# Attention: softmax denominators by a DMA chain, and TensorE's products interleaved

**Trace summary.** How to read it: one execution, slowest core, us unless ns; L and a number is a source line. 1 busy time by engine, 2 the same in 40 slices (tenths; PEclk the granted TensorE clock), 3 DMA queues, 4 the chain that set the end, 5 groups by cost and what they waited for, 6 DMA issues and landing times. The chain is left out here.

```text
span 3466.2 us, 49610 instructions
## 1 busy us (share of the span) xinstructions
PE 2728.9 (79%) x13814; PEld 1401.5 (40%) x13814; DVE 2209.8 (64%) x5103; ACT 1179.6 (34%) x1589; POOL 1259.3 (36%) x1338
## 2 busy tenths in 40 slices
PE   5888885278888728999999999999986774777776
PEld 4555553233333302333334343333334553444444
DVE  7899996678888657666556565656633884323232
ACT  5211112633333303555444444444452221211121
POOL 0566661034434313111111111111102775666666
PEclk6899996589999958999999999999998887878787
DMA  5100003200000034443343433333302212888886
GB/s 182 35 18 18 21 18 130 112 4 0 0 0 0 14 65 83 76 71 62 63 70 66 76 62 63 62 63 62 56 1 46 67 67 68 179 169 173 172 177 126
DMA packets 199318, 242.56 MB, mean 70 GB/s; under 512 B 29325, under 2 KB 138125, under 8 KB 198672
## 3 DMA queue, kind: packets, MB, share of 16 engines
q1 hardware_dynamic: 164368, 176.63, 22.7%
q0 software_dynamic: 34816, 64.17, 10.2%
HBM read 166.40 MB, written 76.69 MB: 70 GB/s over the span
## 5 line engine op out<-in xcount | busy, mean ns | idle before, releaser
L1181 DVE TENSOR_REDUCE att_mx<-att_pm 128x1 f32<-128x512 f32 x1024 | 639.7, 683 | 231.1 <-PE att_pm L1351 225.9
L1249 ACT ACTIVATE att_pT<-att_pex 128x1024 f32<-128x1024 f32 x512 | 520.4, 1025 | 498.8 <-PE att_pex L1377 497.1
L1214 POOL TENSOR_TENSOR att_prt<-att_qf,att_prt 128x512 bf16<-128x512 f32 x64 | 73.9, 1155 | 1006.3 <-ACT att_prt L1242 1006.3
L1351 PE MATMUL att_pm<-att_ks,att_qs 96*128 96x512 bf16 x1024 | 370.0, 402 | 82.3 <-DVE att_mx L1181 55.2
L339 PE MATMUL ssm_y<-ssm_kv,ssm_strip 128*128 128x320 f32 x1280 | 373.4, 442 | 64.7 <-DVEq L386 36.9
L1377 PE MATMUL att_pex<-att_qs,att_ks 99*128 99x512 bf16 x1024 | 312.9, 388 | 10.4 <-ACT att_pT L1249 7.4
L339 PEld LDWEIGHTS ssm_y<-ssm_kv,ssm_strip 128*128 128x128 f32 x1280 | 235.3, 191 | 202.6 <-issue 93.5
L1364 PE MATMUL att_pav<-att_pT,att_va 128*32 128x512 f32 x2048 | 255.2, 617 | 17.7 <-issue 17.7
L372 DVE TENSOR_REDUCE qT<-ssm_terms 128x1024 f32 (+1 forms) x128 | 257.0, 2009 | 0.0
L1351 PEld LDWEIGHTS att_pm<-att_ks,att_qs 96*128 96x128 bf16 x1024 | 92.1, 99 | 397.9 <-DVE att_mx L1181 255.2
L1742 POOL DMA_INDIRECT out<-moe_y,moe_iy x128 | 204.4, 1597 | 57.0 <-issue 56.1
(11 more groups left out here) (269 smaller groups left out, 4624.3 us busy)
## 6 DMA issues: line engine op xcount, KB each, us to landing
qk_parts<-att_prt SPq DMA_DIRECT2D x64, 384.0 KB, 2.5
att_qs<-qk_parts SPq DMA_DIRECT2D x192, 128.0 KB, 4.3
att_ks<-qk_parts SPq DMA_DIRECT2D x192, 128.0 KB, 7.3
moe_wu<-in_L_ffn_w_up SPq DMA_DIRECT2D x64, 256.0 KB, 3.3
tin_xin<-in_x SPq DMA_DIRECT2D x16, 512.0 KB, 3.5
tin_cin<-in_ctx SPq DMA_DIRECT2D x16, 512.0 KB, 4.3
ssm_strip<-kpad SPq DMA_DIRECT2D x32, 256.0 KB, 3.1
tout_xin<-in_x SPq DMA_DIRECT2D x16, 512.0 KB, 3.5
```

What stands on the lines that cost most here:

```text
L1181: nc.vector.tensor_reduce(mx[:, c:c + 1], pm[c % 2][:, :], AX.X, ALU.max).then_inc(S["mx_out"], 1)
L1249: nc.scalar.activation(pT[:, u % 2, h, :, :], pex[h % 2][:, :, :], ACT.Exp, scale=SCALE).then_inc(S["ex_out"], 1)
L1351: nc.tensor.matmul(pm[c % 2][:, :], qs[0:KS, s, j, q * P:(q + 1) * P], ks[0:KS, s, j, :], start=True, stop=True).then_inc(S["mx_mm"], 1)
```

**Starting point.**

| quantity | before |
|---|---|
| time, median of three runs (lowest to highest) | 3466.16 us (3462.96 to 3467.45) |
| time of the profiled execution | 3467.93 us |
| its span | 3466.2 us |
| mean granted TensorE clock | 0.883 of full speed |
| busy share: PE / DVE / ACT / POOL | 79% / 64% / 34% / 36% |
| DMA traffic | 242.56 MB |
| row maxima L1181, DVE, x1024 | 639.7 us busy, 231.1 us idle before |
| exponentials L1249, ACT, x512 | 520.4 us busy, 498.8 us idle before |

**Reference program.**

```python
q = split_heads(einsum('bsf,of->bso', q_in, Wq) + bq)
k = split_heads(einsum('bsf,of->bso', k_in, Wk) + bk)
v = split_heads(einsum('bsf,of->bso', v_in, Wv) + bv)
attn = softmax(einsum('bhqd,bhkd->bhqk', q, k) / 16.0, axis=-1)
out = einsum('bhqk,bhkd->bhqd', attn, v)
out = einsum('bsf,of->bso', merge_heads(out), Wo) + bo
```

**Change tried.** The denominators, which come out of `av` as a 17th row per head, are no longer picked and spread by TensorE. GpSimd stores each `av` result to DRAM (`g`), loads the denominators as a compact tile and the numerators as 256 rows (`d`), VectorE takes the reciprocals (`t`), GpSimd stores them (`s`), loads them repeated 16 times into the tile that held the normalised inputs (`u`), and multiplies (`r`). The output projection (`y`) then contracts 256 rows instead of the 512 padded ones. A consumer of a TensorE result gets its own letter (`o`, `a`, `Q`, `K`, `w`) and stands a step or more later than the matmul. The value's bias is folded into the output bias in the weight stage, and ScalarE, not VectorE, copies the values out of PSUM. In `mixed` TensorE alternates single score tiles with single exponential tiles, and half an `av` comes after every second step.

```diff
-    SIDE = {0: ("l0", "v0"), 1: ("v1",), 2: ("t0",), 3: ("r0",), 4: ("r1",), 5: ("r2",), 6: ("r3",), 7: ("y0", "n0"), 8: ("y1",),
-            9: ("q0",), 11: ("q1",), 13: ("k0",), 15: ("k1",)}
-    BATCH = {"l": -1, "t": -1, "r": -1, "y": -1, "v": 1, "n": 2, "q": 2, "k": 2}
...
+    SIDE = {0: ("l0", "v0"), 1: ("o0", "a0"), 2: ("v1", "g3", "n0"), 3: ("a1",), 4: ("q0", "d0"), 5: ("Q0",), 7: ("q1",), 8: ("Q1", "t0"),
+            9: ("s0",), 10: ("k0",), 11: ("K0",), 12: ("u0",), 13: ("k1", "g0"), 14: ("K1",), 18: ("r0",), 20: ("y0",), 21: ("w0", "g1"),
+            23: ("y1",), 24: ("w1",), 29: ("g2",)}
+    BATCH = {"l0": -1, "o": -1, "g3": -1, "d": -1, "t": -1, "s": -1, "u": -1, "r": -1, "y": -1, "w": -1, "g": 0, "v": 1, "a": 1,
+             "n": 2, "q": 2, "k": 2, "Q": 2, "K": 2}
...
+        spread = xn
...
+        on, od = st.sb("on", [P, RING, L]), st.sb("od", [P, CT, L])
+        den, rden = st.sb("den", [P, DX]), st.sb("rden", [P, DX])
...
+                    wait(dve, S["scaled"], b - 3)
...
+                    dve.wait_ge(S["den_in"], 16 * (b + 1))
+                    wait(dve, S["rc_out"], 16 * b)
+                    nc.vector.reciprocal(rden[:, :], den[:, :]).then_inc(S["rc_done"], 1)
...
+            def carry(c, b):
+
+                wait(pool, carried[c], b)
+                nc.gpsimd.tensor_tensor(pad[:, c:c + 1], zero[:, :], zero[:, :], ALU.add).then_inc(carried[c], 1)
...
+                if kind == "g":
+                    pool.wait_ge(S["o_out"], 1 + NG * b + j + 1)
+                    carry(j, b)
+                    pool.dma_start(vals[s, P * j:P * (j + 1), :], on[:, j % RING, :]).then_inc(moved[j % RING], 16)
+                elif kind == "d":
+                    for slot in range(RING):
+                        pool.wait_ge(moved[slot], PASS * (b + 1))
+                    wait(pool, S["y_mm"], CT * b)
+                    carry(NG, b)
+                    rows = vals[s, HD1:HD1 + 1, :]
+                    rows = bass.AP(tensor=rows.tensor, offset=rows.offset, ap=[[2 * HD1 * L, H1], [DX, L // DX], [1, DX]])
+                    pool.dma_start(den[:, :], rows).then_inc(S["den_in"], 16)
+                    for t in range(CT):
+                        rows = vals[s, 2 * P * t:2 * P * t + 1, :]
+                        rows = bass.AP(tensor=rows.tensor, offset=rows.offset, ap=[[2 * HD1 * L, HH], [L, HD1], [1, L]])
+                        pool.dma_start(od[:, t, :], rows).then_inc(S["od_in"], 16)
+                elif kind == "s":
+                    pool.wait_ge(S["rc_done"], b + 1)
+                    carry(NG + 1, b)
+                    pool.dma_start(inverse.rearrange("h (c x) -> (h c) x", x=DX), rden[:, :]).then_inc(S["rc_out"], 16)
+                elif kind == "u":
+                    pool.wait_ge(S["rc_out"], 16 * (b + 1))
+                    pool.wait_ge(S["qk_mm"], min(4 * (b + 3) + 2, 4 * B) if type(b) is int else 4 * (b + 3) + 2)
+                    carry(NG + 2, b)
+                    for t in range(CT):
+                        rows = inverse[HH * t:HH * t + 1, :]
+                        rows = bass.AP(tensor=rows.tensor, offset=rows.offset, ap=[[L, HH], [0, HD1], [1, L]])
+                        pool.dma_start(spread[:, t, :], rows).then_inc(S["spread_in"], 16)
+                elif kind == "r":
+                    pool.wait_ge(S["spread_in"], 32 * (b + 1))
+                    pool.wait_ge(S["od_in"], 32 * (b + 1))
+                    nc.gpsimd.tensor_tensor(od[:, :, :], od[:, :, :], spread[:, :, :], ALU.mult).then_inc(S["scaled"], 1)
...
-                wait(act, S["y_mm"], CT * b)
-                nc.scalar.copy(on[:, g, :], pav[:, :]).then_inc(S["o_out"], 1)
+                wait(act, moved[g % RING], PASS * b + 16 * (g // RING))
+                nc.scalar.copy(on[:, g % RING, :], pav[:, :]).then_inc(S["o_out"], 1)
...
+                if kind == "a":
+                    act.wait_ge(S["v_mm"], 2 * b + j + 1)
+                    if j == 0:
+                        wait(act, S["pT_free"], U * (b - 1) + 2)
+                    for i in range(2):
+                        o = va[:, s, 2 * j + i, 0:H1 * VW].rearrange("p (h d) -> p h d", d=VW)[:, :, 0:HD1]
+                        nc.scalar.copy(o, pmisc[:, i * C:(i + 1) * C].rearrange("p (h d) -> p h d", d=HD1)).then_inc(S["v_out"], 1)
...
                 elif kind == "y":
-                    for g in range(NG):
-                        mm = nc.tensor.matmul(pmisc[:, :], WoP[:, g, j * P:(j + 1) * P], on[:, g, :], start=(g == 0), stop=(g == NG - 1))
+                    if j == 0:
+                        pe.wait_ge(S["scaled"], b + 1)
+                    for k in range(CT):
+                        mm = nc.tensor.matmul(pmisc[:, :], WoT[:, k, j * P:(j + 1) * P], od[:, k, :], start=(k == 0), stop=(k == CT - 1))
...
-            def step(b, s, n):
+                for i in range(GH):
+                    mm = nc.tensor.matmul(pav[32 * i:32 * i + 32, :], va[:, s, 2 * half + k, (GH * g + i) * VW:(GH * g + i) * VW + 32],
+                                          pT[:, half, i, k, :], start=(half == 0 and k == 0), stop=(half == 1 and k == 1))
+                if k == 1:
+                    mm.then_inc(S["pT_free"], 1)
+
+            def mixed(b, s, n, more):
                 u, h = n // GH, n % GH
                 if type(b) is int and (b, n) == (0, 0):
                     pe.wait_ge(S["filled"], 6)
-                if n == 0:
-                    pe.wait_ge(S["mrow_in"], 48 * (b + 1))
-                pe.wait_ge(S["ex_out"], STEPS * b + n + 1)
                 for k in range(2):
+                    if more:
+                        chunk(b + 1, 1 - s, CPS * n + k)
+                    if n == 0 and k == 0:
+                        pe.wait_ge(S["mrow_in"], 48 * (b + 1))
+                    if k == 0:
+                        pe.wait_ge(S["ex_out"], STEPS * b + n + 1)
                     key = 2 * (u % 2) + k
                     mm = nc.tensor.matmul(pex[h % 2][:, k, :], ks[0:KS + PARTS, s, GH * (u // 2) + h, key * P:(key + 1) * P],
                                           qs[0:KS + PARTS, s, GH * (u // 2) + h, :], start=True, stop=True)
                 mm.then_inc(S["ex_mm"], 1)
-                if h == GH - 1 and u > 0:
-                    av(b, s, u - 1)
+                if h % 2 == 1 and u > 0:
+                    av(b, s, u - 1, h // 2)
```

More of the change, by code:

```diff
@@ L918, with attention_weights @@
 NG = H1 // GH
-def attention_weights(nc, a, norm, wdram, ident, WqT, WkT, WvT, WoP, bq, bk, bo, bvb, den_rows):
+def attention_weights(nc, a, norm, ident, WqT, WkT, WvT, WoT, bq, bk, bo):
     with Stage(nc, "aw") as st:
         norm = norm(st)
-        raw, woT = st.sb("raw", [P, 4, CT, C]), st.sb("woT", [P, CT, C])
-        pt = [st.ps(f"pt{i}", [P, CT, C]) for i in range(4)]
+        raw, bv = st.sb("raw", [P, 4, CT, C]), st.sb("bv", [P, CT])
+        pt, pb = [st.ps(f"pt{i}", [P, CT, C]) for i in range(4)], st.ps("pb", [P, CT])
         loaded, b_loaded = st.sems("loaded", 4), st.sem("b_loaded")
-        t_done, t_out, stored, zero, wo_loaded, sel_done = (st.sem(n) for n in "t_done t_out stored zero wo_loaded sel_done".split())
+        t_done, t_out, b_mm, b_done = (st.sem(n) for n in "t_done t_out b_mm b_done".split())
         block = st.block()
@@ L935, in _ @@
                 sp.dma_start(raw[:, i, :, :], a["L1_xattn_" + n].rearrange("(t p) f -> p t f", p=P)).then_inc(loaded[i], 16)
-            for t, n in ((bq, "bq"), (bk, "bk"), (bo, "bo")):
+            for t, n in ((bq, "bq"), (bk, "bk"), (bo, "bo"), (bv, "bv")):
                 for j in range(CT):
                     sp.dma_start(t[:, j:j + 1], a["L1_xattn_" + n][j * P:(j + 1) * P].rearrange("(p a) -> p a", a=1)).then_inc(b_loaded, 16)
[L939 to L948, removed]
+            sp.wait_ge(b_loaded, 16 * 4 * CT)
         @block.tensor
@@ L957, in _ @@
                 ins.then_inc(t_done, 1)
+            pe.wait_ge(t_out, 4)
+            pe.wait_ge(b_loaded, 16 * 4 * CT)
+            for o in range(CT):
+                for k in range(CT):
+                    ins = nc.tensor.matmul(pb[:, o:o + 1], WoT[:, k, o * P:(o + 1) * P], bv[:, k:k + 1], start=(k == 0), stop=(k == CT - 1))
+            ins.then_inc(b_mm, 1)
         @block.vector
         def _(dve):
-            nc.vector.memset(WoP[:, :, :], 0.0).then_inc(zero, 1)
             norm.all_tiles(dve)
             norm.finish_vector(dve)
-            for i, t in enumerate((WqT, WkT, WvT, woT)):
+            for i, t in enumerate((WqT, WkT, WvT, WoT)):
                 dve.wait_ge(t_done, i + 1)
                 nc.vector.tensor_copy(t[:, :, :], pt[i][:, :, :]).then_inc(t_out, 1)
+            dve.wait_ge(b_mm, 1)
+            nc.vector.tensor_tensor(bo[:, :], bo[:, :], pb[:, :], ALU.add).then_inc(b_done, 1)
+            dve.wait_ge(b_done, 1)
         @block.scalar
@@ L970, in _, with softmax_attention @@
             norm.finish_scalar(act)
[L972 to L982, removed]
```

(137 more changed lines are left out.)

7 lines of the change are left out of this document (removed).

**Estimate beforehand.** TensorE's in-order work, leaving VectorE and then ScalarE idle, was taken to bound the attention. A net 17 us off 81.5 us a batch, 263 us over 15.5 batches, and some 3 us from the weight stage gave 3200 us, range 3150 to 3290.

**Outcome.** The kernel now needs 4.6% less time.

The changed kernel takes 3311.74 us (median of four runs, 3309.71 to 3316.55). The kernel before took 3466.80 us in the runs beside it, and the ratio is 0.9544 with a 95% interval of 0.9507 to 0.9581: 155 us gained, where 266 us had been forecast.

A forecast was written before the change was run, and what follows sets the result against it.

The forecast's parts named there:

- the two sets of matmuls: TensorE in the attention: denominator matmuls, 4.2 us a batch, and spreading matmuls, 5.1 us, come off the path.
- VectorE's multiplications and the handshakes: Attention: VectorE's four multiplications and the handshakes between them go, estimated at 2 us a batch.
- The half projection: TensorE in the attention: half of the output projection comes off the path, 3.7 us a batch.
- the interleaving: Weighted-value product split in halves of 0.96 us: 0.8 us kept of each 1.90-us hole, 4 us a batch.
- What was given back: Attention: 2 us a batch lost again to new waits and to the projection meeting a full queue.
- The named risk: GpSimd's four dependent transfers outlast twenty steps, TensorE waits before the projection; 20 us a batch would end at 3520 us.

**Why the prediction was wrong.**

**The main cause of the gain was seen.** Picking and spreading the denominators on TensorE was on the path. With just this work left out of the kernel before, and nothing put in its place, a batch went from 81.74 to 71.51 us and the kernel to 0.9526 of its time; the whole change gave 71.65 us and 0.9544. Of these 10.2 us a batch, 8.35 lie in the steps that held the work (a batch is done in 32 steps; a step's time is the interval from its first row-maximum reduction to that of the next). About 2 us of the 8.35 are TensorE's clock: in ten of the eleven batches read it fell to half, 1.2 GHz, for 3.4 to 6.8 us during or just after the denominator matmuls, and without this work it fell in none. The prediction had no term for that. The prediction had 9.3 us for the two sets of matmuls, by their busy time, and 2 us on top for VectorE's multiplications and the handshakes. The sum of 11.3 us was 3 us too high, even with the clock's 2 us in what was measured: the last two spreading steps took 1.98 us, and a plain step takes 1.21 us because VectorE then sets its pace, so each spreading of 1.08 us gave back only 0.77 us.

**The half projection was counted in full.** The output projection contracts 256 rows instead of 512, and 3.7 us of its matmuls went. In the kernel without denominators the steps of the projection cost 13.05 us, of which plain steps and their product make 4.39; in the changed kernel, where it lies among other steps, the projection and the update of x cost 5.8 us above plain. So it gained 2.9 us, and 1.0 us of that is the normalisation, which only moved to another step. VectorE's update of x, 2.1 us a time, is as long as before; TensorE fills the two maximum buffers during it and then waits (0.7 and 1.5 us in the batch read).

**The step that failed most is the interleaving.** The weighted-value product on TensorE left VectorE a hole of 1.90 us in four steps. By splitting the product in halves the prediction meant to save 0.8 us of every such hole, 4 us a batch, on the ground that the reduction in flight covers half a product. Measured were two holes of 0.83 us in place of one of 1.90, 6.62 us against 6.81 for four steps. With TensorE's old order put back in the changed kernel a batch took 72.68 us instead of 71.65 as a mean over eleven batches, and even this 1.0 us came by another way than the prediction's: in the five batches whose granted clock stayed at its full level the old order took 71.5 to 71.7 us, no longer than the new one, and in the other six the clock fell to half after TensorE had waited 1.9 us for VectorE's update of x. The same wait was followed by a fall in some batches and not in others; what decides it is not shown. The half product is 1.0 us, but with the exponential tile and the handover the gap between two score tiles is 1.54 us, and it opens once for each half: what the two maximum buffers hold runs out 0.83 us too early, twice.

**What was given back was twice the estimate.** The prediction gave back 2 us for new waits. By the intervals between steps it was some 4.3 us a batch: the query projection behind the update of x was hidden while VectorE was busy with that update; moved to step 4 it costs a hole of 2.1 us, and the normalisation and the values at steps 0 to 3 cost 1 us more; the rest is small pieces in the later steps and at the boundary between batches. Work that was clustered shared its waits; spread over the batch each piece opens its own. This is read from the step intervals and the timelines; no run undid the whole of it alone. One run undid a part: with every copy of a TensorE result back at the step of its matmul, steps 0 to 5 took 11.18 us instead of 13.10, so 1.9 us of the loss came from the later copies. The same run lost 2.2 us in steps 16 to 30, where TensorE waited 2.2 us for the update of x and the clock then fell to half in every batch, and its batch took 71.92 us. Leaving out the denominators alone gives the same batch as all parts together, so halving and interleaving (2.9 + 1.0 us) and this loss (4.3 us) cancel within half a microsecond.

**What was missed.** The loop of two batches, shorter by the instructions that went, took 2.3 us a batch off the boundary between batches. Before, every second boundary had 4.7 us of stall and slow clock, while 16-KB instruction packets arrived throughout the loop: ten of them, 160 KB, in the pass from 1647 us to 1811 us. In the changed kernel none arrived between 1593 and 2339 us, in which its loop returned five times. Written with four batches to a pass, the same work in the same order had 13 packets in a pass, about 104 KB for two batches, and paid 4.9 and 6.4 us at its two returns; the stage grew by 10.8 us. The Trainium skill, "Runtime: NRT & Kernel Launch", section "Instruction fetch mechanics", gives TensorE 128 KiB of instruction memory refilled in 16 KiB blocks, and says that a taken branch whose target isn't in the current window of two pages stalls until that page is fetched. The stall of 3.35 us at the return agrees, and 160 and 104 KB lie on the two sides of the 128 KiB. A window of two pages doesn't agree with the changed loop: by the packets of the run with four batches to a pass it is about 104 KB long, and it returned five times without a packet and without such a stall.

**The named risk did not come.** The DMA chain on GpSimd, feared to outlast the twenty steps before the projection, landed its 256-KB transfers in 4.3 to 5.7 us (medians), and its last multiplication waited 0.2 us for DMA in seven batches; the projection waited for nothing.

**The sum.** Predicted were 13.0 (matmuls) + 2 (multiplications and handshakes) + 4 (interleaving) - 2 (given back) = 17 us a batch. Measured were 8.35 (denominators) + 2.9 (projection) + 1.0 to 1.3 (interleaving: by the old order put back, or by the holes) - 4.3 (given back) + 2.3 (loop) = 10.3 to 10.6, against 10.1 in the trace. Sixteen batches at some 7 us make the 112 us between 3200 and 3312. The loop's 2.3 us were not foreseen and hid a part of the miss. One bound was left out: TensorE's matmuls in the changed kernel are busy 452.9 of the 500 us from 1600 us on by the profile's count, 64.9 us of a batch of 71.65, so the 64 us forecast for a batch would have needed TensorE without any hole.

**What to carry to other kernels.**

Where one engine feeds another through two small buffers, take the worth of removed work from the interval between two steps with and without it, not from its busy time: as soon as the fed engine sets the pace, removing more gains nothing. Count per batch how many separate holes an order of work opens, not how small each is; halving a 1.90-us hole left two of 0.83. Compare batch by batch, with the granted clock beside each, before a difference of a microsecond is put down to an order of work: here it lay wholly in the batches where the clock fell. And look at the boundary of a loop for alternating batch times and a wait for "issue": a loop that no longer has to be fetched again may be worth as much as a part of the change.

**What was not expected of the hardware.**

The stall at the loop's return comes with a second price: after 3.35 us without matmuls the granted clock was 0.57 over the next 3.2 us, and the first product took 3.27 us instead of 1.93 us. The clock also fell while TensorE was busy: before, at 0.50 over the 3.4 us from 1828.1 us on, after 32 matmuls of four columns that took 3.73 us with hardly a gap. The DMA share rose from 0.38 to 0.54 in the middle of the attention (66 to 104 GB/s), and the landing of the score stacks (queries, keys) stayed at 4.4 and 7.2 us, after 4.3 and 7.3 us before.
